# Keys and values of the first attention: from the first stream's scan to the gap behind each stream's scan, with 28 instead of 67 warm-up products

## The chip, the cores and the metric

The kernel runs on all eight cores of one Trainium2 chip; each core takes four of the 32 batch rows and computes on its own, with no exchange. The time is the device time of the slowest core, in microseconds. Three runs of the kernel before took 180.03, 180.30 and 192.37 us; the median is 180.3.

## The reference

Two decoder layers over x (32, 64, 128), with a context of the same shape and a mask of its padded rows. What is computed, in order:

```
layer 0: x += mamba(norm(x))                      # in_proj, conv of 3, softplus step sizes, scan over time
             h = exp(delta * a) * h + delta * b_t * u_t ;  y_t = sum_s h * c_t ;  y = (y + u * D) * silu(gate)
         x += attention(norm(x), keys and values of ctx = ctx @ Wkv, mask)      # 16 heads of 64
         x += 8 experts, the two best per token, gate * up, down (width 256)
layer 1: x += causal self-attention with rotary positions     # 16 heads of 8
         x += attention(norm(x), keys and values of ctx)       # 16 heads of 8
         x += 8 experts, the two best per token, relu (width 512)
```

Weights are float32; the scan has 256 inner channels and 16 states.

## The kernel before

A core's 256 tokens are two tiles of 128, the streams A (t = 0) and B (t = 1). Each stream goes through the list that `program(t)` (line 161) writes, and owns four banks of PSUM, `at(t, 0..3)`. Norm of the input, in_proj, the convolution and the fused step weights are done once for both streams ahead of the lists; `step_bias(0)` stands between `in_proj` and `fuse_steps` on TensorE.

The names of the steps: `steps` makes delta, delta * u and the split B and C rows of a stream. `scan` (line 143) has eight steps of two states: `spread` lays B rows in bank 3 and C rows in bank 1 (TensorE), `decay` the exponentials (ScalarE), `copy_c` copies C rows to SBUF (ScalarE), `scan` is a product into bank 2 and a scan instruction (VectorE), `weigh` the product with C (GpSimd), `add` sums states in bank 0 (TensorE). Then come `gate_y` and `mix` (output projection and residual), `stats` and `norm` (VectorE, the root on GpSimd, a transpose on TensorE, the copy xT on ScalarE), `queries0`, `scores0`, `max0`, `shift0`, `sum0`, `probs`, `values0`, `out0`, then `context` (keys and values of the second layer's context attention), the experts (`up`, `act`, `down`, `route`, `gates`), and the second layer.

`keys0` and `values_c` are the keys and values of the context for the first attention. Before, they stand once, ahead of the list of stream B, for both streams: four pairs of products of 256 columns into banks 4 to 6 (B's banks) copied to KT by ScalarE, and four products of 512 columns copied to V0 by VectorE, which also makes the mask bias0 there. All of it falls into A's scan, and B's first `spread` waits for the last V0 copy.

What sets the order: each engine works strictly through one list of its own. `run` (line 228) takes turns between the streams, and TURNS (line 176) says how many steps of which stream come in each turn, A first. Steps of one engine never overtake; semaphores hold a step until its inputs are there and its bank is free, and what is behind it waits too. So an engine's order is that written by TURNS and the list of `program`.

Warm-up products are bfloat16 products of 512 columns on a tile of zeros, which nothing reads. WARM (line 198) says how many stand ahead of a step; `keep_warm` issues them into a free bank. There are 67 of them, besides 9 at the start and 3 (WARM_NORM) ahead of in_proj, 79 in all.

## Time and profile before

| what | value |
|---|---|
| median of three runs | 180.3 us |
| profiled execution, in all | 178.96 us |
| its span on the slowest core (core 5) | 176.9 us |
| spans of the eight cores | 174.2 to 176.9 us |
| mean granted TensorE clock, core 5 | 0.981 |
| busy share PE / DVE / ACT / POOL | 89 / 70 / 42 / 22% |
| warm-up products | 79, 22.6 us busy |

The span is from the first to the last instruction of one core. PE is TensorE, PEld its weight loads (they overlap), DVE VectorE, ACT ScalarE, POOL GpSimd. A clock of 1.00 is 2.4 GHz, 0.50 is 1.2 GHz. Busy time of PE contains warm-up products.

### The profile page before, as it was taken

The numbers are of one execution on the slowest core, as the hardware profiler recorded it, in microseconds if no ns is written. First come the engines' busy times: TensorE is split into PE (matmuls) and PEld (weight loads), VectorE is DVE, ScalarE is ACT, GpSimd is POOL, SyncE is SP. The second block draws the span as 40 slices with busy tenths as digits, with TensorE's granted clock in tenths as the row PEclk, the third lists the DMA queues.
The fourth block names the chain that finished last, engine by engine and source line by source line (L and its number), as shares of the span: only waits on it lengthen the run. The fifth ranks groups of instructions, "written<-read, shape, count | busy, mean of one in ns | idle before, by whom it ended". The sixth has DMA issues, their size and how long they took to land.

```text
span 176.9 us, 3670 instructions; the slowest of 8 cores (174.2 to 176.9 us)
## 1 busy us (share of the span) xinstructions
PE 157.2 (89%) x1411; PEld 122.8 (69%) x1411; DVE 124.0 (70%) x339; ACT 74.1 (42%) x198; POOL 38.1 (22%) x54
## 2 busy tenths in 40 slices
PE   7597698865896998999997999998999989999994
PEld 2275574643784966979994687694578649988994
DVE  0447799896959998857948986786775355635852
ACT  2165889325457964233331252351046115235220
POOL 5200254550425676010414002001200100000000
PEclk9969999999699999999999999999999999999999
DMA  5998999993000000000000000000000000000001
GB/s 137 240 241 264 344 333 351 362 322 135 0 4 0 4 0 2 0 4 0 0 6 0 4 0 0 4 0 6 0 2 0 4 0 0 4 0 0 4 0 30
DMA packets 2195, 12.40 MB, mean 70 GB/s; under 512 B 377, under 2 KB 1026, under 8 KB 1666
## 3 DMA queue, kind: packets, MB, share of 16 engines
q1 hardware_dynamic: 1744, 11.71, 21.1%
q10 hardware_dynamic: 434, 0.47, 0.8%
q8 instruction: 11, 0.18, 0.4%
q14 instruction: 6, 0.05, 0.1%
HBM read 12.04 MB, written 0.13 MB: 69 GB/s over the span
## 4 chain that ended last, share of the span: by engine, by line
PE 45%; issue 8%; DVE 5%; POOL 1%; ACT 0%; POOLq 0%; DVEq 0%
PE ps L437 42%; PE ps L609 2%; DVE x_res L1159 1%; PE ps L451 1%; POOL swept L909 1%; DVE swept L976 1%; DVE late L1066 1%; DVE xn L959 1%; DVE Kx L1013 0%; DVE stats L952 0%; DVE row_sum L1050 0%; POOLq L243 0%; DVE V L1022 0%; POOL rstd L890 0%; ACT gateT L860 0%
## 5 line engine op out<-in xcount | busy, mean ns | idle before, releaser
L437 PE MATMUL ps<-xT,pack_moe 128*128 128x128 f32 x256 | 33.9, 278 | 0.0
L437 PEld LDWEIGHTS ps<-xT,pack_moe 128*128 128x128 f32 x256 | 30.9, 192 | 2.0 <-issue 1.2
L909 POOL TENSOR_TENSOR swept<-swept,c_copy 128x512 f32<-128x512 f32 x16 | 20.3, 1271 | 28.1 <-DVE swept L976 25.6
L437 PE MATMUL ps<-warm 128*128 128x512 bf16 x79 | 22.6, 406 | 1.2 <-DVE warm L1172 1.2
L780 ACT ACTIVATE decay<-late,pack_mamba 128x128 f32<-128x128 f32 x64 | 20.1, 392 | 4.6 <-DVE late L999 4.6
L890 POOL TENSOR_TENSOR rstd<-var_eps,half 128x1 f32<-128x1 f32 x12 | 6.6, 549 | 71.2 <-DVE var_eps L954 71.2
L976 DVE TENSOR_TENSOR_SCAN swept<-decay,ps 128x512 f32<-128x512 f32 x16 | 19.5, 1220 | 2.5 <-ACT decay L780 0.8
L437 PE MATMUL ps<-swept,ident 128*128 128x256 f32 x64 | 17.1, 392 | 1.8 <-POOL swept L909 1.6
L1159 DVE SCALAR_TENSOR_TENSOR x_res<-ps,gate,x_res 128x128 f32<-128x128 f32 x32 | 11.1, 349 | 10.1 <-PE ps L437 9.3
L437 PEld LDWEIGHTS ps<-swept,ident 128*128 128x128 f32 x64 | 11.3, 191 | 6.0 <-POOL swept L909 3.6
L437 PE MATMUL ps<-pack_moe,pack_keys 128*128 128x128 f32 x96 | 14.1, 283 | 0.2
L762 ACT COPY xT<-ps 128x128 f32<-128x128 f32 x12 | 3.2, 266 | 25.7 <-PE ps L451 25.7
L437 PE MATMUL ps<-pack_moe,swept 128*128 128x128 f32 x96 | 13.7, 279 | 0.0
L437 PEld LDWEIGHTS ps<-warm 128*128 128x128 bf16 x79 | 8.0, 106 | 7.8 <-issue 2.7
L437 PEld LDWEIGHTS ps<-pack_moe,pack_keys 128*128 128x128 f32 x96 | 11.9, 191 | 1.0 <-issue 0.7
L849 ACT ACTIVATE gated<-ps 128x256 f32<-128x256 f32 x16 | 6.1, 384 | 14.6 <-PE ps L437 14.6
L437 PEld LDWEIGHTS ps<-pack_moe,swept 128*128 128x128 f32 x96 | 12.0, 192 | 0.2
L818 ACT ACTIVATE scores<-scores 128x512 f32<-128x512 f32 x12 | 7.6, 631 | 9.3 <-DVE scores L1045 5.0
L968 DVE TENSOR_TENSOR ps<-late,ps 128x512 f32<-128x512 f32 x16 | 11.1, 691 | 0.5
L437 PE MATMUL ps<-xT,pack_attn 128*128 128x128 f32 x48 | 7.9, 327 | 0.9 <-ACT xT L762 0.9
L451 PE MATMUL ps<-ident,xn 128*128 128x128 f32 x12 | 3.7, 312 | 5.2 <-DVE xn L959 5.1
L437 PEld LDWEIGHTS ps<-xT,pack_attn 128*128 128x128 f32 x48 | 7.2, 235 | 1.7 <-issue 1.7
(160 smaller groups left out, 257.3 us busy)
## 6 DMA issues: line engine op xcount, KB each, us to landing
pack_moe<-in_moe SPq DMA_DIRECT2D x1, 4120.0 KB, 36.7
pack_moe<-in_moe SPq DMA_DIRECT2D x1, 3076.0 KB, 24.8
pack_attn<-in_attn SPq DMA_DIRECT2D x1, 1088.0 KB, 15.5
pack_keys<-in_keys SPq DMA_DIRECT2D x1, 1024.0 KB, 9.6
pack_attn<-in_attn SPq DMA_DIRECT2D x1, 514.0 KB, 25.8
pack_steps<-in_steps SPq DMA_DIRECT2D x1, 512.0 KB, 6.1
pack_attnx<-in_attnx SPq DMA_DIRECT2D x1, 385.0 KB, 16.7
pack_shape<-in_shape SPq DMA_DIRECT2D x1, 326.0 KB, 13.5
```

The costliest lines, as they stand in the source:

```text
L437: return pe.matmul(out_ap, lhsT, rhs, start=start, stop=stop)
L451: pe.transpose(at(t, norm_bank(l), P), xn[:, t, :], ident).then_inc(xnT_done[t], 1)
L609: ins = pe.transpose(at(t, probs_bank(k) + j)[:, i * P:(i + 1) * P], scores[:, t, h * P:(h + 1) * P], ident)
L762: act.copy(xT[:, cols(t)], at(t, norm_bank(l), P)).then_inc(xT_ready[t], 1)
L780: ins = act.activation(decay[:, s % RING, i, c, :], delta[:, c, cols(t)], ACT.Exp, scale=a_neg[:, c, n:n + 1])
L818: act.activation(rows_of(t, j), rows_of(t, j), ACT.Exp).then_inc(exp_done[t], 1)
L849: act.activation(gated[:, t, e % RING, :], at(t, e % RING, C0 * P), ACT.Tanh, scale=0.5).then_inc(tanh_done[t], 1)
L890: pool.tensor_tensor(rstd[:, t:t + 1], var_eps[:, t:t + 1], half[:, t:t + 1], ALU.pow).then_inc(rstd_ready[t], 1)
L909: pool.tensor_tensor(weighed[:, s % RING], state[:, s % RING], c_rows, ALU.mult).then_inc(hc_done[t], 1)
L968: dve.tensor_tensor(at(t, 2).rearrange("p (i c t) -> p i c t", i=PAIR, c=NC), du[:, :, cols(t)].unsqueeze(1).to_broadcast([P, PAIR, NC, P] ...
L976: dve.tensor_tensor_scan(state[:, s % RING].rearrange("p i c t -> p (i c t)"), decay[:, s % RING].rearrange("p i c t -> p (i c t)"), at(t, 2),
L1159: dve.scalar_tensor_tensor(x_res[:, t, :], at(t, 3, D), gate[:, t, e:e + 1], x_res[:, t, :], ALU.mult, ALU.add).then_inc(acc_done[t], 1)
```

## The change

Keys and values are made per stream. `keys0(t, j)` makes half of the keys of stream t, four products of 128 columns into that stream's bank 3 or 1 (`context_bank`), once B rows and C rows there have been read; both halves stand between the last `weigh` and the last `add` of the stream's own scan. `values_of_context(t, j)` follows behind `gate_y` in the same banks, after the keys were copied out. All four copies are on ScalarE. The mask has its own step on VectorE, behind the fifth scan step of A. Norm 1 goes to bank 0. Because keys weights are now needed after the first stream's experts have begun, the experts' `hidden[0]` moves from the keys pack to the tile `pack_front`, which holds the packs w_in and steps. `step_bias(0)` moves ahead of in_proj, and the 3 products of WARM_NORM go. TURNS is new for all four engines, and WARM has 28 products instead of 67. In `mix` a semaphore of its own is replaced by the counting one of VectorE.

```diff
+FRONT = ("w_in", "steps")
...
-        steps += [("scan", t, s), ("weigh", t, s), ("add", t, s)]
+        steps += [("scan", t, s), ("weigh", t, s)]
+        if s == STEPS - 1:
+            steps += [("keys0", t, 0), ("keys0", t, 1)]
+        steps.append(("add", t, s))
+        if t == 0 and s == STEPS // 2:
+            steps.append(("masks", t))
...
-    if t == 1:
-        steps += [("keys0", t, u) for u in range(HP // 2)] + [("values_c", t, i) for i in range(2 * NP)]
-    steps += [("steps", t)] + scan(t) + [("gate_y", t), ("mix", t), ("stats", t, 1), ("norm", t, 1)]
+    steps += [("steps", t)] + scan(t) + [("gate_y", t), ("values_c", t, 0), ("values_c", t, 1), ("mix", t), ("stats", t, 1), ("norm", t, 1)]
...
 WARM = {
-    ("gate_y", 0): 3,
-    ("norm", 0, 2): 3,
-    ("norm", 0, 5): 1,
-    ("norm", 1, 1): 5,
+    ("gate_y", 0): 2,
+    ("norm", 1, 2): 1,
     ("norm", 1, 3): 3,
-    ("norm", 1, 4): 2,
-    ("out1", 0, 1): 2,
-    ("out1", 0, 2): 2,
-    ("out1", 1, 1): 5,
-    ("queries0", 0, 0): 2,
-    ("queries_x", 0): 2,
-    ("queries_x", 1): 2,
-    ("scores0", 1, 0): 2,
+    ("out1", 1, 2): 1,
+    ("probs", 0, 0, 0): 4,
+    ("queries0", 0, 0): 4,
     ("scores1", 0, 1, 0): 3,
-    ("scores1", 0, 2, 0): 2,
-    ("scores1", 1, 1, 0): 12,
-    ("turn_out", 0, 1): 3,
-    ("turn_out", 1, 1): 1,
-    ("up", 0, 1, 0): 2,
+    ("scores1", 1, 1, 0): 6,
+    ("turn_out", 0, 2): 1,
     ("values0", 0, 0): 3,
-    ("values1", 0, 1, 0): 2,
-    ("values1", 1, 1, 0): 5,
 }
-WARM_START, WARM_NORM, WARM_CONV = 9, 3, 0
+WARM_START, WARM_CONV = 9, 0
 WARM_COLUMNS = 512
-WARM_BANK = {"gate_y": 3, "queries0": 2, "scores0": 0, "probs": 2, "values0": 0, "up": 0, "project1": 0, "scores1": 1, "values1": 2,
+WARM_BANK = {"gate_y": 2, "queries0": 2, "scores0": 0, "probs": 2, "values0": 0, "up": 0, "project1": 0, "scores1": 1, "values1": 2,
              "turn_out": 3, "out1": 0, "queries_x": 0}
 
 
...
-            return 3 if l == 2 else 1
+            return {1: 0, 2: 3}.get(l, 1)
+
+        def context_bank(j):
+            return (3, 1)[j]
...
-            def keys0(_, u):
-                if u == 0:
+            def keys0(t, j):
+                if j == 0:
                     pe.wait_ge(loaded["keys0"], 32)
                     pe.wait_ge(ctxT_ready, 1)
-                    pe.wait_ge(gate_ready, 1)
-                if u >= 3:
-                    pe.wait_ge(k0_ready, u - 2)
-                for h in range(2):
-                    hp = 2 * u + h
-                    ins = mm(ps[:, 4 + u % 3, h * T:(h + 1) * T], w_kv0[:, hp * P:(hp + 1) * P], ctxT[:])
-                ins.then_inc(k0_done, 1)
-
-            def values_of_context(_, i):
-                t, half = divmod(i, 2)
-                pe.wait_ge(k0_ready, min(HP // 2, HP // 2 + i - 2))
-                if i >= 3:
-                    pe.wait_ge(v0_ready, i - 2)
-                mm(bank(4 + (HP // 2 + i) % 3), ctxT[:, cols(t)], w_kv0[:, HP * P + half * 512:HP * P + (half + 1) * 512]).then_inc(v0_done, 1)
+                    pe.wait_ge(bu_done[t], STEPS)
+                else:
+                    pe.wait_ge(c_copied[t], STEPS // 2)
+                for i, h in enumerate(pairs(j)):
+                    ins = mm(at(t, context_bank(j))[:, i * P:(i + 1) * P], w_kv0[:, h * P:(h + 1) * P], ctxT[:, cols(t)])
+                ins.then_inc(kv0_done[t], 1)
+
+            def values_of_context(t, j):
+                pe.wait_ge(kv0_ready[t], j + 1)
+                mm(at(t, context_bank(j)), ctxT[:, cols(t)], w_kv0[:, HP * P + j * 512:HP * P + (j + 1) * 512]).then_inc(kv0_done[t], 1)
 
...
-                    pe.wait_ge(v0_ready, 2 * NP)
...
                 (queries0, j == 1)
+                else:
+                    pe.wait_ge(kv0_ready[t], 3)
...
-                pe.wait_ge(k0_ready, HP // 2)
+                pe.wait_ge(kv0_ready[t], (2, 4)[j])
...
-            fill(bank(2), WARM_NORM)
-            in_proj()
             pe.wait_ge(ones_set, ROW)
             pe.wait_ge(b_dt_loaded, 16)
             step_bias(0)
+            in_proj()
             fuse_steps()
...
-            def copy_keys0(_, u):
-                act.wait_ge(k0_done, u + 1)
-                act.copy(KT[:, 2 * u:2 * u + 2, :].rearrange("p h t -> p (h t)"), bank(4 + u % 3)).then_inc(k0_ready, 1)
+            def copy_keys0(t, j):
+                act.wait_ge(kv0_done[t], j + 1)
+                act.copy(KT[:, j * HP // 2:(j + 1) * HP // 2, cols(t)], at(t, context_bank(j)).rearrange("p (h i) -> p h i", i=P)).then_inc(kv0_ready[t], 1)
+
+            def copy_values0(t, j):
+                act.wait_ge(kv0_done[t], 3 + j)
+                act.copy(V0[:, t, j * 512:(j + 1) * 512], at(t, context_bank(j))).then_inc(kv0_ready[t], 1)
 
...
+            def masks(t):
+                dve.wait_ge(loaded["keys0"], 32)
+                link(dve.tensor_scalar(bias0[:], mask_in[:], -NEG, NEG, ALU.mult, ALU.add))
+                b3 = bias0[:].rearrange("p (b j) -> p b j", b=GB)
+                dve.tensor_tensor(b3, b3, causal16[:].unsqueeze(1).to_broadcast([P, GB, S]), ALU.min).then_inc(bias0_ready, 1)
```

The order around the change that the new lists give, each engine's own (A0 is step 0 of stream A, w a number of warm-up products):

```
TensorE before: ... addA4 stepsB addA5 addA6 addA7 [w3] gate_yA spreadB0 normA1 [w2] queries0A0 queries0A1 scores0A0 scores0A1 spreadB1 addB0 addB1 ...
TensorE after:  ... addA3 stepsB spreadA3 addA4 addA5 addA6 keys0A0 keys0A1 addA7 spreadB0 [w2] gate_yA values_cA0 values_cA1 normA1 [w4] queries0A0 queries0A1 scores0A0 ...
TensorE after:  ... addB6 keys0B0 keys0B1 normA2 addB7 upA0 routeA gate_yB values_cB0 upA1 upA2 downA0 values_cB1 normB1 upA3 queries0B0 downA1 queries0B1 scores0B0 ...
ScalarE after:  ... stepsB copy_cA3 decayA7 keys0A0 decayB0 keys0A1 copy_cB0 decayB1 values_cA0 values_cA1 normA1 decayB2 queries0A0 ...
VectorE before: ... scanB2 out0A0 scanB3 scanB4 scanB5 out0A1 contextA0 contextA1 statsA2 scanB6 normA2 scanB7 routeA actA0 gate_yB ...
VectorE after:  ... scanB2 scanB3 scanB4 scanB5 scanB6 scanB7 out0A1 contextA0 contextA1 statsA2 normA2 gate_yB routeA mixB actA0 statsB1 normB1 gatesA actA1 downA0 ...
```

## Rows read from the trace of the kernel before

**Rows 1.** The page: busy us, PE clock in 40 slices, one group of instructions.

```profile
PE 157.2 (89%) x1411; PEld 122.8 (69%) x1411; DVE 124.0 (70%) x339; ACT 74.1 (42%) x198; POOL 38.1 (22%) x54
...
PEclk9969999999699999999999999999999999999999
...
L909 POOL TENSOR_TENSOR swept<-swept,c_copy 128x512 f32<-128x512 f32 x16 | 20.3, 1271 | 28.1 <-DVE swept L976 25.6
```

**Rows 2.** Windows of core 5: length, busy us (x instructions) by engine, clock, DMA.

```profile
18.30:38.10 19.80, 17.38 (x91) 11.88 (x89) 17.81 (x24) 14.74 (x43) 8.89 (x7) 1.00 1.00 341
...
38.10:44.80 6.70, 2.91 (x20) 1.95 (x19) 5.01 (x17) 2.91 (x9) 1.81 (x2) 1.00 0.42 174
...
99.60:123.10 23.50, 23.12 (x227) 18.33 (x223) 18.50 (x59) 8.57 (x21) 1.51 (x3) 1.00 0.01 2
...
129.60:143.20 13.60, 13.26 (x124) 10.27 (x123) 8.36 (x34) 5.37 (x17) 0.96 (x2) 1.00 0.00 1
...
143.20:155.60 12.40, 11.44 (x123) 9.57 (x122) 6.89 (x20) 4.01 (x10) 0.55 (x1) 1.00 0.01 1
```

**Rows 3.** The same windows for the warm-up tile alone.

```profile
99.60:123.10 23.50, 4.54 (x16) 1.69 (x16) 0.00 (x0) 1.00 0.01 2
...
129.60:143.20 13.60, 4.52 (x17) 1.59 (x17) 0.00 (x0) 1.00 0.00 1
```

**Rows 4.** Timeline, start: start us, duration, engine, operation, idle before.

```profile
11.44 0.75 PE L437 MATMUL ps<-early 1*128 1x128 f32 x4
```

**Rows 5.** Timeline, scan of the first stream.

```profile
18.35 0.69 DVE L968 TENSOR_TENSOR ps<-late,ps 128x512 f32<-128x512 f32 x1
...
19.85 1.22 DVE L976 TENSOR_TENSOR_SCAN swept<-decay,ps 128x512 f32<-128x512 f32 x1 [0.81 <-ACT decay L780]
...
24.30 1.02 PE L437 MATMUL ps<-pack_keys,ctxT 128*128 128x512 f32 x2
...
25.54 0.68 DVE L1169 COPY V<-ps 128x512 f32<-128x512 f32 x1
...
36.84 1.22 DVE L976 TENSOR_TENSOR_SCAN swept<-decay,ps 128x512 f32<-128x512 f32 x1
```

**Rows 6.** Timeline, queries, first maxima, a copy, the second stream's queries.

```profile
45.18 0.27 ACT L762 COPY xT<-ps 128x128 f32<-128x128 f32 x1 [0.24 <-PE ps L451]
...
45.59 3.65 PE L437 MATMUL ps<-xT,pack_attn 128*128 128x128 f32 x16
...
50.58 0.69 DVE L1042 TENSOR_REDUCE row_max<-ps 128x8 f32<-128x512 f32 x1 [1.87 <-PE ps L437]
...
56.09 0.59 ACT L822 COPY probsT<-ps 128x512 f32<-128x512 f32 x1 [0.86 <-PE ps L609]
...
76.66 1.95 PE L437 MATMUL ps<-xT,pack_attn 128*128 128x128 f32 x16
```

**Rows 7.** Timeline, scan of the second stream and what follows.

```profile
54.93 0.67 DVE L968 TENSOR_TENSOR ps<-late,ps 128x512 f32<-128x512 f32 x1
...
67.61 1.22 DVE L976 TENSOR_TENSOR_SCAN swept<-decay,ps 128x512 f32<-128x512 f32 x1
...
68.00 1.07 PE L437 MATMUL ps<-xT,pack_moe 128*128 128x128 f32 x8
...
71.40 0.42 DVE L1028 TENSOR_TENSOR y_sum<-y_sum,ps 128x256 f32<-128x256 f32 x1
...
80.58 1.15 PE L437 MATMUL ps<-KT,QT 64*64 64x64 f32 x32
```

**Rows 8.** Timeline, second stream's scores behind the warm-ups, and its last norm.

```profile
125.38 2.76 PE L437 MATMUL ps<-warm 128*128 128x512 bf16 x12
...
126.96 0.29 DVE L1070 TENSOR_TENSOR q<-late 128x128 f32<-128x128 f32 x1
...
155.58 0.33 PE L451 MATMUL ps<-ident,xn 128*128 128x128 f32 x1 [0.40 <-DVE xn L959]
```

**Rows 9.** Window of core 0, same columns as rows 2.

```profile
98.00:99.00 1.00, 1.00 (x7) 1.00 (x6) 0.97 (x3) 0.00 (x0) 0.00 (x0) 0.50 0.00 0
```

More of the change, by code:

```diff
@@ L258, in build @@
         packs, w = {}, {}
+        front = sb("pack_front", [P, sum(n for name in FRONT for _, n in PACKS[name])])
+        used = 0
+        for name in FRONT:
+            size = sum(n for _, n in PACKS[name])
+            packs[name] = front[:, used:used + size]
+            used += size
         for pack_name, parts in PACKS.items():
-            packs[pack_name] = sb(f"pack_{pack_name}", [P, sum(n for _, n in parts)])
+            if pack_name not in FRONT:
+                packs[pack_name] = sb(f"pack_{pack_name}", [P, sum(n for _, n in parts)])
             at = 0
@@ L342, in build @@
         hidden = [x.rearrange("p (r c i) -> p r c i", r=RING, c=C1) for x in
-                  (packs["keys0"][:, 0:RING * C1 * P], weighed.rearrange("p r i c t -> p (r i c t)"))]
+                  (front[:, 0:RING * C1 * P], weighed.rearrange("p r i c t -> p (r i c t)"))]
         ps = ctx.enter_context(nc.psum_tensor("ps", [P, 8, 512], F32))
@@ L359, in build @@
             "b_spread c_spread c_copied decay_ready bu_done scan_done hc_done y_added")
-        yg_ready, mamba_done, x_mixed = by_stream("yg_ready mamba_done x_mixed")
-        k0_done, k0_ready, v0_done, v0_ready, bias0_ready = signals("k0_done k0_ready v0_done v0_ready bias0_ready")
+        yg_ready, mamba_done = by_stream("yg_ready mamba_done")
+        bias0_ready = signal("bias0_ready")
+        kv0_done, kv0_ready = by_stream("kv0_done kv0_ready")
         cx_done, kx_lin, kx_wide, vx_ready = by_stream("cx_done kx_lin kx_wide vx_ready")
@@ L614, in values0 @@
                 pe.wait_ge(pT_ready[t], j + 1)
-                pe.wait_ge(v0_ready, 2 * NP)
                 for i, h in enumerate(pairs(j)):
@@ L882, in _ @@
             act.activation(a_exp[:], a_neg, ACT.Exp).then_inc(a_exp_ready, 1)
-            run("scalar", {"steps": steps_of, "context": context, "decay": decays, "keys0": copy_keys0, "copy_c": copy_c, "norm": norm, "queries0": queries0, "shift0": lambda t, j: exps(t, 0, j), "max1": exps, "probs": probs,
+            run("scalar", {"steps": steps_of, "context": context, "decay": decays, "keys0": copy_keys0, "values_c": copy_values0, "copy_c": copy_c, "norm": norm, "queries0": queries0, "shift0": lambda t, j: exps(t, 0, j), "max1": exps, "probs": probs,
                  "values0": values0, "turn_out": turn_out, "queries_x": queries_x, "gates": gates, "up": up, "expert_bias": expert_bias})
@@ L1036, in mix @@
                 dve.wait_ge(mamba_done[t], 1)
-                dve.tensor_tensor(x_mix[:, t, :], x_in[:, t, :], at(t, 2, D), ALU.add).then_inc(x_mixed[t], 1)
-                dve.wait_ge(x_mixed[t], 1)
+                link(dve.tensor_tensor(x_mix[:, t, :], x_in[:, t, :], at(t, 2, D), ALU.add))
             def max0(t, j):
@@ L1191, in _ @@
             dve.wait_ge(u_ready, NC)
-            run("vector", {"steps": steps_of, "scan": scan_step, "values_c": values_of_context, "context": context, "gate_y": gate_y, "mix": mix, "stats": stats_of, "norm": norm, "max0": max0,
+            run("vector", {"steps": steps_of, "scan": scan_step, "masks": masks, "context": context, "gate_y": gate_y, "mix": mix, "stats": stats_of, "norm": norm, "max0": max0,
                  "shift0": shift0, "sum0": sum0, "out0": out0, "rotate": rotate, "max1": max1, "scale_out": scale_out, "out1": out1,
```

14 lines of the change are left out of this document (4 added, 10 removed), and 17 rows, old and new, of the table TURNS.

## The prediction

> **What bounds the kernel now.** I read the page's busy shares and slices first [rows 1], then the busy time by stage [rows 2], then the same windows for the warm-up products alone [rows 3], then the timeline at the places the diff touches [rows 4 to 8], and one window of another core [rows 9]. Three regimes are to be seen. Up to 38.1 us VectorE works 17.81 of 19.80 us: the scan of the first stream. From 38.1 to 68.8 the second stream's scan shares VectorE with the first stream's attention. From 68.8 to the end TensorE is busy nearly all the time (23.12 of 23.50 us, 13.26 of 13.60), but part of that is warm-up products: 4.54 and 4.52 us of two stages [rows 3]. Twelve in a row take 2.76 us, so (2.76 - 0.38) / 11 = 0.216 us each [rows 8]. Idle time of TensorE is largest from 38.1 to 44.8 (2.91 busy of 6.70), and the stretch after it pays: the slice from 44.2 us has 0.6 of the clock [rows 1], sixteen query products take 3.65 us there and 1.95 us for the second stream [rows 6]. That is 1.2 against 2.4 GHz, after the idle gap.
>
> The sum is made on the profiled execution: span 176.9 us, 178.96 us in all, so 2.06 us outside the span. It is below the fastest of the three timed runs (180.03) and 1.3 below their median, which I add back at the end.
>
> **The change, part by part.** A is the first stream, B the second. I walked the four engines' orders written by TURNS, each step with its duration before.
>
> Start. step_bias(0), 0.75 us of TensorE between in_proj and fuse_steps [rows 4], moves ahead of in_proj, where it takes the place of three warm-up products while ScalarE copies xT. fuse_steps, and with it w_step and the scan, start 0.6 earlier. The transfer it waits for is 1 KB, issued 6 us before; were it late, in_proj would be, at a cost of up to the same 0.6. Its bounds are -0.6 and +0.6; 0.6 earlier is taken, since its 1 KB is issued right behind w_in, which in_proj itself needs. DMA issues and their order are unchanged, the two front packs only lie in one tile.
>
> Scan A. Eight steps of 0.69 + 1.22 with 0.1 between need 16.1 us; VectorE takes 19.7 from the first product to the end of the last scan [rows 5] because four V0 copies of 0.68 (now ScalarE's), the mask and some waits lie between. Left are 0.8 for the first decay, 0.6 for the mask, and about 0.4 for one late spread: stepsB (2.2 us) now stands before spreadA3 and runs as TensorE comes free, so the seventh step waits a little. 17.9 instead of 19.7: the scan ends 0.6 + 1.8 = 2.4 earlier, near 35.6. The keys of A wait for the last B rows and C copy, and run between addA6 and addA7, covered by POOL's weighing (1.27 us a step [rows 1]); without that cover 0.9 us would be exposed.
>
> The gap. Keys and values for one stream are the columns that stood in the scan before, so TensorE's sum is unchanged. ScalarE, strictly in order, now copies keys A1, C, decayB1 and both values (0.59 each, as the probability copies [rows 6]) before the xT copy. xn would be ready at 42.4, but xT only at 44.0 instead of 45.45: 1.0 of the 2.4 is given back. The new wait of queries 1 on the first value copy ends before xT does, so nothing queues behind it; that of scores 1 on all four copies likewise. The removed wait of spreadB0 on the V0 copies ended long before delta in both kernels. bias0 is ready some 17 us before the scores, hidden[0] moves onto w_in and steps, long read by then, and x_mixed becomes another semaphore: all three nothing.
>
> Clock at the queries. Before, TensorE did gate_y, one spread and five warm-ups here. Now there are two value products of 0.5 (such a pair took 1.02 in the scan [rows 5]), gate_y, the spread and six warm-ups, the last four right ahead of the queries; the keys end at 36.9 and addA7 at 38.0. I take the clock to stay at 2.4 GHz: 3.65 - 1.95 = 1.7 gained. Bounds are 0 (it falls as before) and 1.7. A0's maxima then start at 47.4 instead of 50.58 [rows 6]: 2.4 - 1.0 + 1.7 = 3.1.
>
> Scan B. Six steps run unbroken after sum0 of A, 12.2 us, where 13.9 went from 54.93 to 68.83 [rows 7], interleaved with A's residual, context and statistics. The scan ends near 64.0, 4.8 earlier. But what was interleaved now comes after it: residual 0.3, context 0.6, statistics 0.65, POOL's root and the normalising 1.0. TensorE stands at normA2 until 66.7 with addB7 queued behind, so upA0.0 starts at 67.9 (68.00 before) and VectorE's gate_yB, behind normA2 and waiting for addB7, at 68.0 (71.40 before [rows 7]). So the 4.8 are gone for A's experts and 3.4 are left for B. B's normalised rows, queries and scores follow through gatesA0, actA0.1 and downA0.0 on VectorE, all in front of downA0.1 on TensorE; there 1.3 more goes. Scores B end near 79.6 against 81.7 [rows 7]: **2.1 earlier**. To 99.6 both orders are the same but for one warm-up.
>
> Experts B with attention A, 99.6 to 123.1. 16 warm-ups become 5 (three before norm B3 stay): 11 x 0.216 = 2.4 off a stage with 0.4 idle. VectorE (18.5 of 23.5 busy) then gates through act and down: 1.7 survives.
>
> Project and scores B1. Twelve warm-ups end at 125.38 + 12 x 0.216 = 127.97, and the scores start there though the query rows were ready at 127.25 [rows 8]. With six, and normA5 moved behind the rotation, they start 0.7 + 0.3 = **1.0** earlier.
>
> 129 to the end. 18 warm-ups out, one in: 17 x 0.216 = 3.7. Before values B1 (5) and out1 B1 (5) experts' products now stand in their place, so the waits of probabilities and xT are covered; 1.3 idle from 129.6 to 155.6 [rows 2] shrinks to about 0.6. I take **4.4** (3.7 + 0.7), 3.5 of it by norm B5 and 0.9 in the tail, since downA1.5 now stands ahead of that norm. Bounds: 2.0, if VectorE's and ScalarE's chains hold as the experts stage suggests (1.7 of 2.4 survives, and the new neighbours wait too), and 5.0.
>
> Sum: 2.1 + 1.7 + 1.0 + 4.4 = 9.2.
>
> Clock later on. Core 0 has a second stretch at half clock around 98 to 101 [rows 9], behind project1A with its three warm-ups; core 5 has none there. After the change B's project stage has 3 + 6 instead of 3 + 12, and the products after out1 A2 go. I count one more stretch at 1.2 GHz on the slowest core, at the 1.7 that the queries show. The Trainium skill, TensorE: Matmul & The Clock Gate, "What's actually happening", says that the low clock is the default and only recent activity lifts it; this rule speaks against taking 39 products out, and the fall at 44.2 us agrees with it. By it alone the result is the first rival's.
>
> So 9.2 - 1.7 = 7.5: span 169.4, in all 171.5, on the scale of the timed median **172.8 us**.
>
> **Rivals.**
> 1. *The low clock spreads.* Places: the gap (as before, 1.7 not gained), project B1, out1 B1, norm B4. For it: both kinds of stretch in the trace follow thin TensorE work. Against: the windows from 99.6 on are full of experts' products, and warm-ups are replaced by them and not by nothing. Gap plus two: 9.2 - 3 x 1.7 = 4.1, or 176.2 in timed terms.
> 2. *The chains hold, not the products.* Warm-ups stood in waits, so taking them out turns busy TensorE into idle. For it: scale_out, xT copies and top-k lie on VectorE and ScalarE, and 54.93 to 68.00 shows a gain eaten whole by order. Against: where the order changes, an expert's 0.9 us of products takes the place of the warm-ups, and that is work to be done anyway. Walk halved from 99.6 on: 2.1 + 0.8 + 0.5 + 2.2 - 1.7 = 3.9, or 176.4.
> 3. *Slower.* The clock stays at 1.2 GHz through the stage 129.6 to 155.6, where 17 products go: TensorE's work there, 13.26 + 11.44 less 4.5 of warm-ups = 20.2 us, takes 3.65 / 1.95 - 1 = 0.87 more, 17.6; 12 if a third hides in waits. With the gap unmended 180.3 - 9.2 + 1.7 + 12 = 184.8. It decides from five and a half stretches of 1.7 on (9.2 / 1.7). Against: the sites keep neighbours of 0.9 us of experts' products each.
> 4. *Nothing changes.* ScalarE's values ahead of xT give back what the scan gains and the new order stalls: within 1 us of 180.3. The diff does change all four orders, so I see little for it.
>
> **Numbers.** Forecast 0.52; clock spreads 0.20; chains hold 0.15; nothing 0.06; slower 0.05; 0.02 for all at full clock, 171.1. About 2% (3.6 us, up to 176.7) is what measurements of this kernel tell from no change. Faster by that: forecast, most of the first rival, half the second: 0.76. Same 0.18, slower 0.06 (with 0.01 from the fourth). Range 168.5 to 178.5: the all-warm walk less 2.6 for sizes, to both rivals with 2 us of unknown waits above.
>
> **What would show it.** Last scan of A ends near 35.6; queries A take 1.95 us; B's last scan ends near 64 while upA0.0 starts near 68; scores B end near 79.6; normB5 (155.58 before [rows 8]) near 147.3 at full clock, 149.0 with one low stretch; warm-ups number 37, not 79. Wrong if queries A take 3.65 us, if VectorE waits in scan A for spreads by more than 1 us, or if more than two stretches show a granted clock of 0.5 on the slowest core.

## The result: 175.3 us, and the profile after

The changed kernel takes **175.3 us** (175.14, 175.26 and 175.33; one further execution took 173.71 and one 185.58); the kernel before ran at 180.03 and 180.30 beside it. The ratio is **0.971, 95% interval 0.962 to 0.980**: faster, by some 5 us where 7.5 were forecast. The profiled execution took 175.26 us in all. Its slowest core, 6, has a span of 173.5 us against 176.9 of core 5 before, so 3.4 us less in this pair. In some executions of most kernels here some cores, always in pairs (0-1, 2-3, 4-5, 6-7), run at about 0.83 of the clock and the time is mostly 5 to 9% longer; times and ratios below leave these out, e2 and y2 had no others, so that no time is given for them, their start is read on all cores and their later stages on the cores at full clock, and the 14 products at their start are not shown to bring it, since z9 with 14 had it in four of six executions and the untouched kernel beside it in six of eleven.

The page of after, as [rows 1]: busy shares, and the clock in 40 slices of 4.3 us.

```profile
span 173.5 us, 3615 instructions; the slowest of 8 cores (167.8 to 173.5 us)
PE 153.3 (88%) x1385; PEld 123.3 (71%) x1385; DVE 122.5 (71%) x335; ACT 75.5 (44%) x202; POOL 38.1 (22%) x54
...
PEclk9999858999999999999999969999999999999999
```

A low stretch is a stretch in which the row PEclk falls towards 0.5. That at 44 us is gone; others stand at 20 to 27 us, where the keys' products stood before, and at 99 to 102 us. The timeline of core 6 at the start (start us, duration, engine, operation), the counterpart of [rows 4]:

```profile
6.29 0.91 PE L455 MATMUL ps<-ident,xn 128*128 128x128 f32 x2 [1.02 <-DVE xn L961]
7.12 1.22 PE L441 MATMUL ps<-early 1*128 1x128 f32 x4
8.27 3.78 PE L441 MATMUL ps<-xT,pack_front 128*128 128x256 f32 x8
11.85 2.90 PE L441 MATMUL ps<-pack_front 128*128 128x256 f32 x8
```

The same on core 1, the fastest:

```profile
5.62 0.76 PE L455 MATMUL ps<-ident,xn 128*128 128x128 f32 x2 [0.73 <-DVE xn L961]
6.31 0.71 PE L441 MATMUL ps<-early 1*128 1x128 f32 x4
6.94 1.99 PE L441 MATMUL ps<-xT,pack_front 128*128 128x256 f32 x8
```

In_proj, the first eight products of 256 columns, takes nearly twice its 1.99 us on core 6, and 2.87 to 3.78 on seven cores of eight. Before, seven of eight had 1.93. On core 6 the two transposes ahead of it (the first row) are longer too, 0.91 against 0.76.

VectorE of core 6 in scan A, as [rows 5]: first scan, mask with the product of GpSimd that runs at the same time, last scan.

```profile
20.47 1.22 DVE L978 TENSOR_TENSOR_SCAN swept<-decay,ps 128x512 f32<-128x512 f32 x1 [0.81 <-ACT decay L782]
...
29.96 1.26 POOL L911 TENSOR_TENSOR swept<-swept,c_copy 128x512 f32<-128x512 f32 x1 [0.84 <-DVE swept L978]
30.10 1.27 DVE L1166 TENSOR_TENSOR bias<-bias,causal 128x256 bf16<-128x256 bf16 x1
...
36.63 1.22 DVE L978 TENSOR_TENSOR_SCAN swept<-decay,ps 128x512 f32<-128x512 f32 x1 [0.50 <-DVE ps L970]
```

The gap and the queries of A on the same core, as [rows 6]:

```profile
45.15 0.28 ACT L760 COPY xT<-ps 128x128 f32<-128x128 f32 x1
...
45.65 1.95 PE L441 MATMUL ps<-xT,pack_attn 128*128 128x128 f32 x16
...
48.94 0.69 DVE L1043 TENSOR_REDUCE row_max<-ps 128x8 f32<-128x512 f32 x1 [0.42 <-PE ps L441]
```

The queries take 1.95 us where they took 3.65, on all eight cores. Scan B ends unbroken, and then all that it was interleaved with stands behind it (as [rows 7]):

```profile
64.40 1.22 DVE L978 TENSOR_TENSOR_SCAN swept<-decay,ps 128x512 f32<-128x512 f32 x1
65.53 0.26 DVE L1059 TENSOR_TENSOR x_res<-x_mix,ps 128x128 f32<-128x128 f32 x1
...
67.81 0.35 DVE L961 TENSOR_SCALAR xn<-x_res,mean_var,rstd 128x128 f32<-128x128 f32 x1 [0.66 <-POOL rstd L892]
68.21 0.33 PE L455 MATMUL ps<-ident,xn 128*128 128x128 f32 x1
68.38 1.03 PE L441 MATMUL ps<-swept,ident 128*128 128x256 f32 x4
69.25 1.05 PE L441 MATMUL ps<-xT,pack_moe 128*128 128x128 f32 x8
69.45 0.42 DVE L1030 TENSOR_TENSOR y_sum<-y_sum,ps 128x256 f32<-128x256 f32 x1 [1.29 <-PE ps L441]
```

**One table for all kernels.** The slowest core depends on its start; the stages behind are the same on nearly all cores to about 0.03 us, except where a low stretch falls in. So I cut each core's VectorE timeline at the same instructions and compare stages. Scan A is first to last scan start; "to B0" from there to B's first scan; "to max A" on to A's first maxima; scan B on to B's last scan start; "to A3", "to B3", "to B5" the normalising instructions of those norms (norm 3 of stream A, norms 3 and 5 of stream B); then the end of VectorE's last instruction. Values are the level of the undisturbed cores; a bracket gives how many of eight lie higher, and where. Where it says 8, no core was undisturbed and the median stands.

| kernel | first scan, median / slowest | scan A | to B0 | to max A | scan B | to A3 | to B3 | to B5 | end |
|---|---|---|---|---|---|---|---|---|---|
| before | 17.4 / 19.9 | 17.0 | 8.61 | 4.96 (8) | 17.03 | 25.3 | 29.85 (5: 31.48) | 32.41 | 19.74 |
| after | 18.7 / 20.5 | 16.16 | 8.63 (4: 10.1) | 3.68 | 15.46 | 27.98 | 28.74 (1: 30.33) | 29.21 | 19.57 |
| x1, old order, 28 | 18.4 / 19.7 | 17.0 (2: 17.4) | 8.61 | 3.68 (4: 5.3, 1: 6.5) | 17.24 | 24.87 | 29.29 (1) | 30.14 | 19.75 (2: 22.9) |
| x2, new order, 67 | 18.4 / 20.3 | 16.16 | 8.85 (6: 10.1) | 3.50 | 15.46 | 29.69 | 30.15 (4: 31.75) | 33.04 | 19.57 |
| y1, new order, none | 20.1 / 21.2 | 16.16 | 8.62 (1) | 3.69 | 15.46 | 27.99 | 30.17 (3: 31.7, 32.9) | 33.98 (8) | 19.57 |

### The profile page after: what moved, and what is told of

Read it like the earlier page. It is cut to its first block, busy times and chain, and to the rows that moved or that the text cites. A ratio compares the mean times of both kernels' runs of the same rounds, so it can differ in the third digit from the quotient of the medians.

```text
span 173.5 us, 3615 instructions; the slowest of 8 cores (167.8 to 173.5 us)
## 1 busy us (share of the span) xinstructions
PE 153.3 (88%) x1385; PEld 123.3 (71%) x1385; DVE 122.5 (71%) x335; ACT 75.5 (44%) x202; POOL 38.1 (22%) x54
## 4 chain that ended last, share of the span: by engine, by line
PE 46%; issue 20%; DVE 10%; POOL 4%; ACT 0%; POOLq 0%; DVEq 0%
PE ps L441 43%; DVE swept L978 2%; PE ps L609 2%; POOL rstd L892 2%; POOL scores L915 1%; PE ps L455 1%; DVE xn L961 1%; DVE ps L970 1%; DVE row_max L1043 1%; DVE scores L1046 1%; POOL swept L911 1%; DVE V L1024 1%; DVE late L1067 1%; DVE stats L954 1%; POOL x_res L900 0%
## 5 line engine op out<-in xcount | busy, mean ns | idle before, releaser
L441 PE MATMUL ps<-xT,pack_moe 128*128 128x128 f32 x256 | 35.9, 286 | 0.4 <-ACT xT L760 0.4
L441 PEld LDWEIGHTS ps<-xT,pack_moe 128*128 128x128 f32 x256 | 32.6, 199 | 3.1 <-issue 2.9
L911 POOL TENSOR_TENSOR swept<-swept,c_copy 128x512 f32<-128x512 f32 x16 | 20.3, 1269 | 28.5 <-DVE swept L978 28.5
L441 PE MATMUL ps<-swept,ident 128*128 128x256 f32 x64 | 18.5, 426 | 3.0 <-POOL swept L911 3.0
L782 ACT ACTIVATE decay<-late,pack_mamba 128x128 f32<-128x128 f32 x64 | 20.1, 393 | 2.3 <-DVE late L1001 2.3
L441 PE MATMUL ps<-pack_moe,pack_front 128*128 128x128 f32 x96 | 14.0, 282 | 0.2
L441 PE MATMUL ps<-warm 128*128 128x512 bf16 x37 | 11.7, 441 | 1.2 <-DVE warm L1169 1.2
L441 PEld LDWEIGHTS ps<-pack_moe,pack_front 128*128 128x128 f32 x96 | 12.0, 191 | 0.8 <-issue 0.5
L441 PE MATMUL ps<-bc_split,sel 96*128 96x128 bf16 x64 | 5.6, 239 | 5.4 <-DVE ps L970 4.7
L441 PEld LDWEIGHTS ps<-bc_split,sel 96*128 96x128 bf16 x64 | 4.5, 109 | 6.7 <-DVE ps L970 4.9
L824 ACT COPY probsT<-ps 128x512 f32<-128x512 f32 x12 | 7.0, 582 | 5.0 <-PE ps L609 4.9
L609 PE MATMUL ps<-ident,scores 128*128 128x128 f32 x48 | 7.3, 275 | 0.6 <-POOL scores L915 0.6
```

The lines of the kernel that those rows point to most:

```text
L441: return pe.matmul(out_ap, lhsT, rhs, start=start, stop=stop)
L609: ins = pe.transpose(at(t, probs_bank(k) + j)[:, i * P:(i + 1) * P], scores[:, t, h * P:(h + 1) * P], ident)
L782: ins = act.activation(decay[:, s % RING, i, c, :], delta[:, c, cols(t)], ACT.Exp, scale=a_neg[:, c, n:n + 1])
L824: act.copy(probsT[:, t, j * HP // 2:(j + 1) * HP // 2].rearrange("p h q -> p (h q)"), at(t, probs_bank(k) + j)).then_inc(pT_ready[t], 1)
L911: pool.tensor_tensor(weighed[:, s % RING], state[:, s % RING], c_rows, ALU.mult).then_inc(hc_done[t], 1)
```

## The experiments

**Order and number of products apart: x1, x2, y1.** x1 is before with after's WARM (its 3 products ahead of in_proj stay), x2 is after with before's WARM, y1 is after with an empty one.

```diff
-WARM = {("gate_y", 0): 2, ...}      # after, 28
+WARM = {("gate_y", 0): 3, ...}      # x2: the 67 of before
+WARM = {}                           # y1
```

> The order of before with the 28 products of the change (the 3 ahead of in_proj stay). Theory 1, the gain is that of the order and the fewer products only take cover away: scan A stays at 17.0 us and scan B at 17.0, norm B3 to norm B5 stays near 32, low clock stretches grow in number; time 180 to 184 us. Theory 2, the fewer products are themselves a good part of the gain, since in the second layer they stood on the path: both scans stay as before, but norm B3 to norm B5 falls from 32.4 us to some 29.5 and the time to 176 to 178 us.

Measured: 176.7 us, ratio 0.983 (0.976 to 0.990).

> The order of the change with before's 67 products (without the 3 ahead of in_proj). Theory 1, the order alone makes the gain: scans of 16.2 and 15.5 us, norm B3 to norm B5 at 29.2, time 174.5 to 176 us. Theory 2, the products of the second layer were on the path: scans as with the change, but norm B3 to norm B5 at 31 to 33 us and the time 177.5 to 179.5 us.

Measured: 182.6 us, ratio **1.014** (1.005 to 1.023).

> The changed kernel with none of its 28 products left (the 9 at the start stay). If each product that stands beside an idle moment costs nothing and the 28 keep the clock up: low clock stretches come back at the queries of A (B's first scan to max A from 3.68 to 5 us, as before) and in the second layer, time 177 to 181 us. If the products are on the path as the comparison of 67 with 28 showed (norm B3 to norm B5 33.04 against 29.21 with 26 fewer there), what is left costs too: norm B3 to norm B5 at 27.5 to 28.5, time 173.5 to 175 us, faster where no low stretch comes.

Measured: 181.1 us, ratio **1.012** (1.002 to 1.022).

So neither half alone is the whole gain. Fewer products give the larger part in the old order (0.983); with the old 67 the new order gives nothing (1.014, which is less than 2% from no change); with 28 the new order is at 0.971 against 0.983, though these intervals overlap; and with none it is back above 1. x2 is 3 us above its own highest expectation: the products cost in all three TensorE stages, 1.7 (to A3), 1.4 (to B3) and 3.8 us (to B5), where the theory had only the last. In the old order the same cut gives 0.4, 0.6 and 2.3.

By the table the parts can be told apart. Fewer products, before to x1: 3.1 us. The new order with the same 28, x1 to after, on undisturbed cores: 1.2 us, which is 0.8 in scan A, 0.6 to B3, 0.9 to B5 and 0.2 at the end, less 1.3 from max A to A3 (42.1 to 43.4). To this comes the clock at A's queries. That is the order's doing and not the products': the sixteen query products take 1.95 to 2.02 us on all eight cores in the new order, with 67, 28 or no products, and in the old one 2.9 to 3.65 on all eight with 67 and 2.5 to 3.6 on five with 28. Core 5 of y1 and core 2 of x1:

```profile
45.54 2.02 PE L430 MATMUL ps<-xT,pack_attn 128*128 128x128 f32 x16 [0.63 <-ACT xT L749]
```

```profile
44.69 3.62 PE L425 MATMUL ps<-xT,pack_attn 128*128 128x128 f32 x16
```

What in the new order does it, the value products or the keys behind them, was not taken apart. Windows of core 4 of x2, split at the transposes of norms B3, A5, B4 and B5 (start:end, length, busy us of PE, PEld, DVE, ACT, POOL with counts, clock, DMA share, GB/s):

```profile
125.36:131.31 5.95, 5.50 (x40) 3.07 (x41) 3.81 (x14) 0.27 (x1) 0.97 (x2) 1.00 0.00 1
131.31:144.73 13.42, 13.07 (x124) 10.25 (x122) 7.94 (x31) 5.28 (x16) 0.62 (x2) 1.00 0.00 1
144.73:158.40 13.67, 12.88 (x134) 10.80 (x133) 7.78 (x24) 5.30 (x15) 0.88 (x2) 1.00 0.00 1
```

The same cuts on core 6 of after:

```profile
123.11:128.08 4.97, 4.15 (x33) 2.24 (x33) 3.72 (x13) 0.27 (x1) 0.97 (x2) 1.00 0.01 3
128.08:139.02 10.94, 10.33 (x111) 8.82 (x107) 7.81 (x31) 5.28 (x16) 0.55 (x1) 1.00 0.01 2
139.02:152.32 13.30, 12.72 (x131) 10.65 (x131) 7.88 (x24) 5.30 (x15) 0.96 (x2) 1.00 0.00 1
```

And on core 7 of y1:

```profile
123.71:129.94 6.23, 4.66 (x28) 2.87 (x29) 3.73 (x13) 0.27 (x1) 0.97 (x2) 0.51 0.01 4
129.94:144.41 14.47, 13.85 (x111) 11.73 (x108) 8.01 (x31) 5.40 (x16) 0.55 (x1) 0.74 0.00 0
144.41:157.71 13.30, 12.51 (x130) 10.59 (x131) 7.88 (x24) 5.31 (x15) 0.96 (x2) 1.00 0.01 1
```

In the middle window 16 products (4.07 us) go from x2 to after and it shrinks by 2.48 us; the 111 that are left are real work. In y1 they are the same 111 and take 3.5 us more, at a clock of 0.74. So some of the 28 had held it; that it was those around norm B3, six of them (1.47 us) in the first window, is argued, as they were not taken out by themselves. This is my prediction's rival 1, one cut further on: it decides below 28 products, not at 28.

**Scan B unbroken: x3.** All four lists have A's out0 to norm 2 back inside B's scan, two steps ahead of its end.

```diff
-VectorE: ... scanB5 scanB6 scanB7 out0A1 contextA0 contextA1 statsA2 normA2 gate_yB
+VectorE: ... scanB5 out0A1 contextA0 contextA1 statsA2 scanB6 normA2 scanB7 gate_yB
-TensorE: ... addB6 keys0B0 keys0B1 normA2 addB7 upA0
+TensorE: ... addB4 normA2 addB5 upA0 routeA0 addB6 keys0B0 keys0B1 addB7
```

> The changed kernel with A's out0, context, stats and norm 2 inside B's scan on all four engines, as before the change. If the unbroken scan B only moves time from B's scan to A's experts: max A to B's last scan rises from 15.46 to 17.0 us and from there to norm A3 falls from 27.98 to 26.4, sum 43.4 unchanged, time 175.3. If the unbroken scan is worth something: the sum rises to 44 or more. If it harms: the sum falls to 42.1, the value with before's order and 28 products, time 174.

Measured: 178.4 us (one execution); scan B 18.24, to A3 28.31, sum 46.5 against 43.4 on all cores. The unbroken scan is worth 3.1 us against this interleaving of the new lists: the scan is longer and what follows is too. It is no gain over the old lists: with the scan interleaved and no keys at its end the sum was 42.3 before and 42.1 in x1. That the keys of B make this difference is argued, not shown.

**The start: e1, e2, x4, z1, z4.** e1 puts the 3 products back with step_bias still ahead of in_proj, z4 step_bias behind it without the 3, z1 both (the start of before). e2 has 14 instead of 9 products at the start. x4 has 12, and also the two edits of scan A below.

```diff
             for t in range(STREAMS):
                 norm(t, 0)
+            fill(bank(2), 3)        # e1, z1
+            in_proj()               # z1, z4
             pe.wait_ge(ones_set, ROW)
             pe.wait_ge(b_dt_loaded, 16)
             step_bias(0)
-            in_proj()               # z1, z4
...
-WARM_START, WARM_CONV = 9, 0
+WARM_START, WARM_CONV = 14, 0       # e2 (12: x4)
```

> The changed kernel with its three products behind the first two transposes put back, step_bias(0) still ahead of in_proj. Theory 1 (the three products held the clock for in_proj): in_proj's eight products take 1.93 us on nearly all cores instead of 2.9 to 3.8; they start 0.65 us later, so the first scan starts 1.2 us earlier on the median core, and the time falls from 175.2 to about 174.0. Rival (the four one-row products of step_bias in that place let the clock fall): in_proj stays at 3.3 to 3.7 us on most cores and the time rises by 0.6 to 175.8.

> The changed kernel with 14 instead of 9 warm-up products at the very start, where TensorE waits for x anyway, none behind the transposes. Theory 1 in its general form (what counts is how long TensorE stood idle before in_proj, not where the products are): in_proj at 1.93 us on nearly all cores and no delay, first scan 1.8 us earlier on the median core, time about 173.4. Rival (only products right ahead of in_proj count): in_proj stays at 2.9 to 3.8 us, time 175.2.

> The changed kernel with the masks ahead of A's first scan step, 22 products inside scan A, and 12 instead of 9 at the start. If the missing 2.5 us of the forecast lie at the start and in scan A: in_proj takes 1.99 us on all eight cores, the first scan starts at 17.0 to 18.5 us, scan A takes 15.5, from its last step to B's first 8.63 on all cores, all later stages as in the changed kernel (3.68, 15.46, 27.98, 28.74, 29.21, 19.57), so the slowest core ends at 167 to 169 us and the time is 169 to 171 us. Rival: the later stages don't follow, or low clock stretches come back where the extra products end, and the time stays at 173 to 175.5 us; or a die is held at 0.83 of the clock as with 14 products at the start, 184 to 187 us.

> The changed kernel with before's start word for word: 3 products between the transposes and in_proj, step_bias behind in_proj. If the half clock of in_proj comes from the start of the change, it takes 1.93 us on at least 6 of 8 cores (before: 7 of 8) and the first scan starts at 17.4 us in the median, 1.3 earlier than in the changed kernel; time 173.5 to 175. If its cause is elsewhere, in_proj stays at 3 to 3.8 us on most cores and the first scan at 18.7.

> The changed kernel with step_bias behind in_proj again and still without the 3 products. If step_bias ahead of in_proj was what cost the clock (its two small products and their wait leave TensorE nearly idle for 1.2 us), in_proj takes 1.93 us on 5 or more cores and the first scan starts at 17.7 us in the median. If the 3 products carry it, in_proj stays at 3 to 3.8 us on 6 or more cores, the first scan at 18.5. If both are needed, something between, 2 to 4 cores at 1.93.

| kernel | at the start | 3 products | step_bias | cores with in_proj at 2.0 us or less | first scan, median / slowest | time, ratio |
|---|---|---|---|---|---|---|
| before | 9 | yes | behind | 7 | 17.4 / 19.9 | 180.3 |
| after | 9 | no | ahead | 1 | 18.7 / 20.5 | 175.3, 0.971 |
| e3 (mask first) | 9 | no | ahead | 2 | 18.9 / 20.6 | 174.0, 0.965 |
| e1 | 9 | yes | ahead | 2 | 20.1 / 21.3 | 175.8, 0.975 (0.964 to 0.987) |
| z4 | 9 | no | behind | 2 | 19.2 / 21.9 | 175.2 (one execution) |
| z1 | 9 | yes | behind | 6 | 17.8 / 19.4 | 172.7 (one execution) |
| z7 (z1, mask first) | 9 | yes | behind | 3 | 19.0 / 19.8 | 172.2, 0.958 |
| x4 | 12 | no | ahead | 7 | 17.0 / 21.6 | 171.9, 0.956 (0.949 to 0.963) |
| e2 | 14 | no | ahead | 8 | 17.3 / 18.5 | none given |

Of x4 the profiled execution is the slowest of five, 174.2 us, and its ratio leaves it out; its core 3 gives the 21.6.

Core 7 of after and core 7 of z1, both with transposes of 0.76 us:

```profile
6.31 0.76 PE L455 MATMUL ps<-ident,xn 128*128 128x128 f32 x2 [1.23 <-DVE xn L961]
7.00 0.71 PE L441 MATMUL ps<-early 1*128 1x128 f32 x4
7.64 3.30 PE L441 MATMUL ps<-xT,pack_front 128*128 128x256 f32 x8
```

```profile
5.91 0.76 PE L455 MATMUL ps<-ident,xn 128*128 128x128 f32 x2 [0.89 <-DVE xn L962]
6.50 0.81 PE L441 MATMUL ps<-warm 128*128 128x512 bf16 x3
7.15 1.93 PE L441 MATMUL ps<-xT,pack_front 128*128 128x256 f32 x8
9.01 0.71 PE L441 MATMUL ps<-early 1*128 1x128 f32 x4
```

Core 1 of z1, to be read against core 6 of after:

```profile
6.00 0.91 PE L455 MATMUL ps<-ident,xn 128*128 128x128 f32 x2 [0.74 <-DVE xn L962]
6.71 1.49 PE L441 MATMUL ps<-warm 128*128 128x512 bf16 x3
7.99 3.12 PE L441 MATMUL ps<-xT,pack_front 128*128 128x256 f32 x8
```

The counts of the table mix two kinds of cores, and the transposes, which come ahead of both edits, tell them apart. In all profiled executions with 9 products at the start, 33 of 96 cores not counting e1 and z4 have slow transposes, 0.9 us instead of 0.76. None of these has in_proj at 2.0: it takes 3.4 to 3.8 us there with after's start (19 cores of seven kernels) and 2.5 to 3.6 with before's (14 cores of five). On the other cores, with transposes of 0.76, in_proj is at 2.0 or less on 25 of 26 with before's start and on 12 of 37 with after's. In e1 and z4 it is 2 of 5 each. So both edits together, and either one alone, cost in_proj its full rate on most cores with transposes of 0.76; the others were slow before the edits begin, and core 6, the slowest of after, is one of these. Before had none of them in its profiled execution, z7 had five of eight: that is luck of the execution. More products at the start help in either order: with 12 in_proj is at 2.0 or less on 23 of 24 cores (x4, z6, z8), with 14 on all 24 (e2, y2, z9). The one slow core of x4 began its transposes at 7.5 us, over 1 us later than the others.

In time, before's start gives 1.7 us with the mask first (e3 to z7, four executions each) and 2.6 us from after to z1, of which there is only one execution.

How the low rate shows differs from core to core. One-us windows of core 7 and core 6 of after, in_proj running in both:

```profile
9.00:10.00 1.00, 1.00 (x4) 0.79 (x3) 0.89 (x3) 0.61 (x2) 0.00 (x0) 0.50 1.01 339
```

```profile
9.00:10.00 1.00, 1.00 (x4) 0.82 (x3) 0.00 (x0) 0.40 (x1) 0.00 (x0) 1.00 1.03 330
```

Core 7 is granted 1.2 GHz and in_proj takes 3.30 us. On core 6 the row shows 2.4 GHz, while the products take 3.78: either the row or the clock as cause is wrong there, and by the windows alone that stays open. The Trainium skill, TensorE: Matmul & The Clock Gate, "Seeing it yourself", warns that the recorded clock events can be unreliable. For the clock as cause speaks that all work of core 6 is slow from the transposes on (0.91, then 1.22 for 0.71, then 3.78 for 1.99), and that with 14 products at the start the 3.78 appears on no core.

**Scan A: e3, e4, z7, z5, y2.** e3 makes the mask ahead of A's first scan step, e4 puts 22 products into scan A, where TensorE was idle for 4.69 us.

```diff
     steps = [("spread", t, 0)]
+    if t == 0:
+        steps.append(("masks", t))              # e3, x4, z5 to z8, y2
...
-        if t == 0 and s == STEPS // 2:
-            steps.append(("masks", t))
...
+    ("spread", 0, 1): 8,                        # e4, x4, z5, z6, y2
+    **{("add", 0, s): 2 for s in range(7)},    # all 22 into bank 5
```

> The changed kernel with the mask's two instructions ahead of the first scan step, while VectorE waits for the first exponentials and GpSimd has nothing to do. Theory 2 (beside GpSimd's weighing the second one takes 1.27 us, without it 0.29, and the 0.6 hides in the 0.8 us wait): first scan to last scan of the first stream takes 14.6 us instead of 16.15, and what the gap and the second scan hand on of it reaches the end: time down by 1.0 to 1.5, about 174.0. Rival (the last steps of the scan wait for spreads and ScalarE whatever the mask does): 16.1 becomes 15.6 at best and the time stays within 0.3.

> The changed kernel with 8 warm-up products ahead of the second spread and 2 ahead of each of the first seven state additions of the first scan, in a bank nobody reads, where the keys' products were before. Theory 3 (the low clock at 18 to 27 and at 34 to 41 us comes from TensorE's idle time there since the keys left; it costs only where the keys at the scan's end meet it, 1.5 us from last scan of A to first of B on four cores): no granted clock of 0.5 between 18 and 41 us, last scan A to first scan B 8.6 us on all cores, time down by 0.8 to 1.4. Rival (the products stand in TensorE's order ahead of spreads and additions and delay VectorE): scan A gets longer than 16.2 us and the time rises by 0.5 or more.

e3: 174.0 us, ratio 0.965 (0.954 to 0.976), scan A 16.16 to 15.51. e4: 175.1 us, ratio 0.974 (0.962 to 0.985), scan A 16.16, but 8.63 us to B0 on all eight cores instead of four. That the 22 products do this is not shown: e3, z1, z4 and z7 have 8.63 on all eight cores without them. The mask's second instruction on core 6 of e3:

```profile
19.09 0.29 DVE L1166 TENSOR_TENSOR bias<-bias,causal 128x256 bf16<-128x256 bf16 x1
```

It takes 0.29 us where no GpSimd work runs and 1.27 in after, which is the length of one weigh beside it. With the mask out of the way the seventh step waits 0.81 us for its B rows, whose spread stands behind B's steps on TensorE, and so scan A gains 0.65 us and no more: the theory had 1.5, its rival 0.6. The Trainium skill, SBUF — State Buffer, "SBUF: two separate sides", says that GpSimd and a VectorE operation with two SBUF inputs exclude each other for a whole instruction, and the trace agrees: 1.27 us beside GpSimd's 1.26.

z7 is z1 with the mask first, z5 is z7 with the 22 products, y2 is x4 with 14 at the start and A's fourth spread ahead of B's steps on TensorE.

> The changed kernel with before's start and the masks ahead of A's first scan step, without the 22 products in scan A. If these products only guard against a low clock stretch at the keys that the better start avoids anyway: scan A 15.5 us, from there 8.63 on all cores, core ends at 166.1 to 168.3, time 170.5 to 172 us, no different from the kernel with them. If they are needed, 10.1 instead of 8.63 on some cores and 172 to 173 us.

> The changed kernel with before's start (3 products, step_bias behind in_proj, 9 at the start), the masks ahead of A's first scan step and 22 products inside scan A. If the parts add up: first scan at 17.4 to 19.4 us, scan A 15.6, all else as in the changed kernel, core ends at 166.3 to 168.3, time 170.5 to 172 us. If they don't, 172.5 to 174.

> Masks ahead of A's scan, products inside it, A's fourth spread ahead of B's steps on TensorE, and 14 products at the start. If the start products must only last until x has landed, in_proj takes 1.99 us on all eight cores, even where the transposes start at 7.5 us; scan A falls from 15.6 to 14.8 us as the seventh step no longer waits 0.8 us for its B rows; the slowest core ends at 165 to 167 us, the time is 168.5 to 170.5 us. Rival: 14 products bring the state in which a die runs at 0.83 of its clock in every run, as in the earlier kernel with 14, and all runs take 180 to 187 us. That earlier observation would be chance otherwise.

z7: **172.2 us**, ratio **0.958** (0.956 to 0.960). z5: 175.0 us, 0.971 (0.968 to 0.975): the products in scan A cost it 1.4 us on three cores (16.9 instead of 15.5), where B's and C's spreads wait behind them, and one of these kept the low stretch at 99 us as well. So with 9 at the start they are not needed, and harm. In y2 scan A takes 16.5 on four cores instead of the 14.8 expected: its seventh step waits no more, and the eighth waits longer:

```profile
34.18 1.22 DVE L978 TENSOR_TENSOR_SCAN swept<-decay,ps 128x512 f32<-128x512 f32 x1 [2.20 <-POOL swept L911]
```

**More at the start: z6, z8, z9.** z6 is z5 and z8 is z7 with 12 at the start; z9 is before with 14.

> As the kernel before it in this call, with 12 instead of 9 products at the start, so 15 ahead of in_proj. If the state with four cores at 0.83 comes from the number right at the start (12 did not bring it, 14 did), all eight cores show in_proj at 1.93 us, the slowest core ends at 168 at most and the time is 169.5 to 171 us. If it comes from the sum ahead of in_proj, every run has it, 185 to 188 us.

> The changed kernel with before's start but 12 instead of 9 products at it, and the masks ahead of A's first scan step. If the start is all that separates the slow cores from the fast ones: in_proj at 1.93 us on all eight cores (with 9 it was so on 3 of 8), scan A 15.5, the slowest core ends at 167 us, time 169.5 to 171 us. If the idle stretch in scan A comes back to cost the keys their clock, 10.1 instead of 8.63 us on some cores and 171 to 172.5 us.

> The kernel of before, order and products untouched, with 14 instead of 9 products at the start. If 14 at the start bring the state with four cores at 0.83 whatever follows, all runs take 190 to 193 us with such cores. If it needs the new order, they take 179 to 181 us, and the slowest core, which had in_proj at 3.5 us, ends some 1.5 us earlier.

z6: 172.0 us, ratio 0.954 (0.948 to 0.959), which leaves out the slowest of its four executions (170.6, 170.9, 173.1 and 173.7); z8 took 171.9 and 172.0 us, z9 178.6 and 178.8. With 12 at the start the 22 products in scan A thus make no clear difference: z6 has them and z8 has not. In_proj takes 1.9 to 2.0 us on all eight cores in all three, and the slowest core's first scan comes at 18.1 to 18.4 us.

**The tail: x5.** Down A1.5 behind norm B5 on TensorE again.

```diff
-TensorE: ... upA7 downA5 normB5 upB0
+TensorE: ... upA7 normB5 downA5 upB0
```

> The changed kernel with the eighth-but-two second product of A (down A1.5) behind norm B5 on TensorE again, as before. If that product had covered the wait for the copy behind norm B5, the stage from norm B5 to the end falls from 19.57 us to 19.1; if it does not matter where it stands, the stage stays at 19.5 to 19.6. Time 174.7 to 175.5 us.

Measured: 175.6 us (one execution); from norm B5 to the end 19.78 instead of 19.57, on all cores. The theory falls: the new place is better, by 0.2 us.

## Why the forecast of 172.8 us missed

The direction held and the size did not. The slowest cores of the two profiled executions are 3.4 us apart where the walk gave 7.5; the timed ratio makes it 5 us, since the profiled execution of before was 1.3 us under its median and that of after was not. Three steps failed. The largest is the stretch from 129 us to the end, 4.4 forecast and 2.4 measured; the start, 0.6 forecast, had the wrong sign; and scan A gave 0.8 of 1.8, because of the mask. The gap gave back 0.7 less than forecast, which hid a part.

- **129 to norm B5: 3.5 forecast, 2.2 measured.** The sum was 3.7 for seventeen products and 0.7 for waits that experts' products would cover. The waits were not covered: TensorE is idle for 1.30 us before and 1.19 after between norms A5 and B5, where 0.6 was forecast. The middle window gave 2.48, the one behind -0.25: 0.95 us of A's expert products moved into it. x2 says the same from the other side: with the old 67 the new order takes 33.04 us from B3 to B5 against 32.41 in the old one, so there the order costs 0.6 and only the products pay.
- **Tail: 0.9 forecast, 0.17 measured.** Those expert products left the tail, but they had covered the wait for xT: from norm B5 to the first expert of B it was 1.07 us with 0.9 of them in it, and is 0.78 with nothing in it.
- **Start: +0.6 forecast, -0.6 measured.** I counted the move of step_bias as 0.6 us saved and the three products as filler. Of what they hold up I had written only that a late transfer would cost; that in_proj stood behind them and had lost its rate on one core already (3.52 us on core 5 before) was in the trace and not in the sum. The -0.6 is that of the slowest cores; on the median core the first scan starts 1.3 us later (17.4 to 18.7). A part is luck: core 6 was slow from its transposes on, as told above. z1, with the old start, lands at 172.7, the forecast's number, but not for its reasons: other terms missed too.
- **Scan A: 1.8 forecast, 0.83 measured.** The mask was priced at 0.6 as in the trace before; it is 0.27 + 1.27 in its new place, which is 0.94 of the 0.97 missed. The other steps are 1.99 to 2.11 us apart where I took 2.0, and the eighth waits 0.50, where 0.4 had been counted for a late spread.
- **The gap: -1.0 forecast, -0.27 measured** (last scan A to queries, 8.75 before, 9.02 after). ScalarE's copies before xT are there, but cost a quarter of it.
- **Queries at full clock: 1.7 forecast, 1.70 measured** (queries to first maxima, 4.99 to 3.29).
- **Scan B and what follows: right.** From max A to A3 1.1 us later, where 3.1 at max A were to become 2.1 at scores B. The scan ended at 65.6; gate_yB at 69.45 waited for B's last addition (68.38), which stands behind the transpose of norm A2 (68.21) on TensorE, and A's first expert started behind it at 69.25, as walked.
- **Experts of B with attention of A, 99.6 to 123: 1.7 forecast, 1.1 measured** on cores without a low stretch (29.85 to 28.74).
- **The low stretch: 1.7 priced, 1.6 measured, in the wrong place.** It stayed at 99 to 102, where five cores of before had it and the slowest did not; project B has none. In after one core of eight has it, and that this is the slowest is luck.
- **Project and scores B1: 1.0 forecast, 0.98 measured** (5.95 to 4.97 us).

Rows of before for the items on 123 to 156, same cuts, core 5:

```profile
123.16:129.11 5.95, 5.50 (x40) 3.07 (x41) 3.84 (x14) 0.27 (x1) 0.97 (x2) 1.00 0.01 1
129.11:142.53 13.42, 13.08 (x124) 10.29 (x123) 8.18 (x31) 5.28 (x16) 0.96 (x2) 1.00 0.00 1
142.53:155.58 13.05, 12.09 (x126) 9.79 (x124) 7.56 (x23) 4.28 (x11) 0.55 (x1) 1.00 0.01 1
```

The signs: the last scan of A ended at 37.9 and not at 35.6, the queries took 1.95 us, norm B5 came at 152.3 where 149.0 stood for one low stretch. None of the three signs of being wrong appeared; no sign watched the start, the mask or the waits behind 129 us.

The rivals: the low clock did not spread over the gap and the second layer at 28 products, but it did spread to the place I had not listed, the start. "The chains hold" fits part of the second layer: 2.2 of 3.5.

## What to carry to other kernels

Price filler by what stands behind it, on every core and not on the one read: here three small products and the place of a 0.7 us step held in_proj's rate and were worth 1.7 to 2.6 us, while 39 others cost 3.5 us in the old order and 7.3 in the new. Order and filler have to be set together: fewer products alone gave 0.983, the order alone 1.014, both 0.971, and taking the last 28 out as well 1.012. Where cores differ, look for a row ahead of the edit that already differs, as the transposes do here, before the edit is blamed. The best kernels here restore the old start, or lengthen it, and make the mask before GpSimd starts: 171.9 to 172.2 us, ratios 0.954 to 0.958, which these runs do not tell apart.
